# Mixture-of-experts results sent by plain scatter to slots of their own and summed at the end, instead of scatter-added into the output

## The edit

Each token's row now carries, in its four last columns, slot numbers in place of the token number: twice the token number, plus one for each group that the token chose ahead of the column's group. The kernel reads the column of a tile's own group (`slots`: compare, multiply, reduce, copy on VectorE, in place of one copy) and so gets a row of a new DRAM tensor `yr` for each of the token's two results. An R job's result is sent there by an indirect DMA without an addition, without bounds check, and without the wait for the stored output. Nothing is stored to the output until the end: once all sends have landed, `load_pair` reads both results of 256 tokens at a time (16 loads of 512 KB) into a ring of six buffers, `combine` adds them on VectorE to the rows in SBUF (two additions of 128x512 for each load), and `store` writes the output, 512 KB for each of eight blocks. The order of jobs changes too: seven S jobs, the nineteen R jobs, then the last S job; and `begin` runs ahead of an S job's first item instead of after its last one.

```diff
--- before.py
+++ after.py
@@ -995,13 +995,14 @@
 
             pool.memset(half[:, :], -0.5).then_inc(s_half, 1)
             pool.wait_ge(s_half, 1)
-            numbers(t["token"][:, :], [[P, NT]], 0, 1)
+            numbers(t["token2"][:, :], [[2 * P, NT]], 0, 2)
             numbers(r["first_row"], [[0, QT], [T, NG]], 0, 0)
             link(pool.memset(r["every"], 1.0))
             link(pool.tensor_copy(r["earlier"], r["every"]))
             link(pool.affine_select(out=r["earlier"], in_=r["earlier"], compare_op=ALU.is_gt, fill=0.0,
                                     base=0, pattern=[[1, P]], channel_multiplier=-1))
             numbers(r["steps8"], [[BW, NB]], 0, 0)
+            numbers(t["group4"][:, :], [[1, NG]], 0, 0)
             numbers(r["tile_no"], [[1, NTILES]], 0, 0)
             numbers(r["tile_16"], [[E, NTILES]], 0, 0)
             link(pool.memset(r["upto4"], 1.0))
@@ -1242,7 +1243,10 @@
     yield dve.tensor_scalar(wsum, wsum, RSCALE, None, ALU.mult)
     xe = t["xe"][:, g * QT:(g + 1) * QT, :]
     dve.tensor_tensor(xe[:, :, D:D + E], score, wsum.unsqueeze(2).broadcast_to([P, QT, E]), ALU.mult)
-    yield dve.tensor_copy(xe[:, :, D + E:XW], t["token"][:, g * QT:(g + 1) * QT].unsqueeze(2).broadcast_to([P, QT, XW - D - E]))
+    slots = xe[:, :, D + E:XW]
+    yield dve.tensor_copy(slots[:, :, 0], t["token2"][:, g * QT:(g + 1) * QT])
+    for k in range(1, NG):
+        yield dve.tensor_tensor(slots[:, :, k], slots[:, :, k - 1], mask[:, :, k - 1], ALU.add)
 
 
 def count_places(pe, t, g, out):
@@ -1313,11 +1317,14 @@
                                     t["xe"][:, n, :], None).then_inc(t["s_sent"], 16)
 
 
+FIRST_S = 7
+HALVES = 2 * NB
 
 
 def experts(nc, t, d, project_sync, project_scalar, project_gpsimd, project_vector, project_tensor):
 
-    jobs = [("S", b) for b in range(NB)] + [("R", r) for r in range(NTILES)]
+    jobs = [("S", b) for b in range(FIRST_S)] + [("R", r) for r in range(NTILES)] \
+        + [("S", b) for b in range(FIRST_S, NB)]
     job_of = {job: q for q, job in enumerate(jobs)}
     items, ends = [], []
     for q, (kind, x) in enumerate(jobs):
@@ -1326,6 +1333,8 @@
         ends.append(len(items))
     item_of = {(q, k): it for it, (q, k, last) in enumerate(items)}
     tile_items = [it for it, (q, k, last) in enumerate(items) if jobs[q][0] == "R"]
+
+    final = len(jobs) - 1
 
     weighed_at = {("R", q + 1): 1 for q in range(len(jobs) - 1) if jobs[q + 1][0] == "R"}
     uses = [("L", 0), ("T", 0)]
@@ -1358,7 +1367,12 @@
         wst = sb("wst", [P, 2 * 2 * WU], F32R)
         wup = wst[:, 0:8 * NS * I].rearrange("p (a b n) -> p a b n", a=2, b=2)
         wdn = wst[:, 8 * NS * I:4 * WU].rearrange("p (a b n) -> p a b n", a=2, b=2)
-        xb_of = [xb] * (NB - 1) + [yo[:, 1, :, :]]
+        yab = [cwb[:, 0:2, :], cwb[:, 2:4, :]]
+        yab += [wst[:, i * 4 * D:(i + 1) * 4 * D].bitcast(F32).rearrange("p (i n) -> p i n", i=2) for i in range(3)]
+        yab += [yo[:, 0, :, :].rearrange("p i n -> p (i n)").rearrange("p (i n) -> p i n", i=2)]
+        ring = len(yab)
+        pick = sb("pick", [P, TPB, NG], F32)
+        slot = sb("slot", [P, 2, TPB], F32)
         idt = sb("idt", [P, 4, TPB], I32)
         tp = ctx.enter_context(nc.psum_tensor("tpe", [P, NS, BW], F32))
         hg = [ctx.enter_context(nc.psum_tensor(f"hg{i}", [P, BW], F32)) for i in range(2)]
@@ -1367,13 +1381,13 @@
         counted = tp[:, 0, 0:2 * QT * NG]
 
         s_xs, s_xb, s_cws = sem("tile_in"), sem("block_in"), sem("cw_out")
-        s_xb7 = sem("last_block_in")
         s_cwb = [sem(f"cw_in{k}") for k in range(EPG)]
+        s_yab = [sem(f"pair_in{i}") for i in range(6)]
         s_sc, s_out, s_took = sem("rows_out"), sem("block_out"), sem("block_taken")
         s_tp, s_tpf, s_hi = sem("turned"), sem("turned_read"), sem("high")
         s_u, s_d, s_sg, s_pr, s_ahi, s_act = sem("up"), sem("down"), sem("silu"), sem("product"), sem("act_high"), sem("act_low")
-        s_cu, s_z, s_idt = sem("weighted_up"), sem("results_taken"), sem("tokens_taken")
-        s_wu, s_wd, s_gx, s_pre = sem("up_copied"), sem("down_copied"), sem("gated"), sem("started")
+        s_cu, s_z, s_pick, s_slot, s_idt = sem("weighted_up"), sem("z_ready"), sem("picked"), sem("slot_sum"), sem("slots")
+        s_wu, s_wd, s_gx, s_pre, s_ab, s_sum = sem("up_copied"), sem("down_copied"), sem("gated"), sem("started"), sem("pair_a"), sem("summed")
 
         s_route, s_mask, s_table = sem("router_chain"), sem("chosen"), sem("table_ready")
         s_sig, s_x1, s_rows = t["s_sig"], t["s_x1"], t["s_rows"]
@@ -1394,14 +1408,15 @@
                 need = needs(sp)
 
                 def load_block(b):
-                    if b < NB - 1:
-                        need("pre", s_pre, b)
-                    sp.dma_start(xb_of[b], d["x1"][b].rearrange("p (i c) -> p i c", c=D)
-                                 ).then_inc(s_xb if b < NB - 1 else s_xb7, 16)
+                    need("pre", s_pre, b)
+                    if b == FIRST_S:
+                        need("tp", s_tp, written[("C", job_of[("R", NTILES - 1)])])
+                        need("idt", s_idt, NTILES)
+                    sp.dma_start(xb, d["x1"][b].rearrange("p (i c) -> p i c", c=D)).then_inc(s_xb, 16)
 
                 def load_tile(r):
                     if r == 0:
-                        need("pre", s_pre, NB - 1)
+                        need("pre", s_pre, FIRST_S)
                         need("sent", t["s_sent"], 16 * TG * NT)
                     else:
                         need("tp", s_tp, written[("C", job_of[("R", r - 1)])])
@@ -1422,27 +1437,36 @@
                         src = d["cwt"][k:E * NTILES - EPG + k + 1, :][bass.ds(row, 1), :]
                         sp.dma_start(cwb[:, k, :], src.broadcast_to([P, BW])).then_inc(s_cwb[k], 16)
 
+                def load_pair(h):
+                    need("sc", s_sc, 16 * TPB * NTILES)
+                    need("cu", s_cu, EPG * NTILES)
+                    need("d", s_d, ends[job_of[("R", NTILES - 1)]])
+                    need("sum", s_sum, h - ring + 1)
+                    sp.dma_start(yab[h % ring], d["yr"][BW * h:BW * (h + 1), :].rearrange(
+                        "(i p k) c -> p i (k c)", p=P, k=2)).then_inc(s_yab[h % ring], 16)
+
                 def store(b):
-                    need("took", s_took, b + 1)
+                    need("sum", s_sum, 2 * b + 2)
                     sp.dma_start(d["out"][TPB * b:TPB * b + TPB, :, :].rearrange("i p c -> p i c"),
                                  xe[:, TPB * b:TPB * b + TPB, 0:D]).then_inc(s_out, 16)
 
                 need("sig", s_sig, 2)
                 for b in range(NB):
                     need(f"x1{b}", s_x1[b], 16)
-                load_block(NB - 1)
-                for b in range(NB - 1):
+                for b in range(FIRST_S):
                     load_block(b)
-                    if b >= 2:
-                        store(b - 2)
                 need("table", s_table, 1)
                 load_tile(0)
                 for r in range(NTILES):
                     weights(r)
-                    if r == 0:
-                        for b in range(NB - 3, NB):
-                            store(b)
-                need("sc", s_sc, 16 * TPB * NTILES)
+                for b in range(FIRST_S, NB):
+                    load_block(b)
+                for h in range(ring):
+                    load_pair(h)
+                for b in range(NB):
+                    for h in range(2 * b + ring, min(2 * b + ring + 2, HALVES)):
+                        load_pair(h)
+                    store(b)
                 need("out", s_out, 16 * NB)
 
             @block.gpsimd
@@ -1474,10 +1498,8 @@
                     need("sc", s_sc, 16 * TPB * r)
                     need("z", s_z, 2 * r + i // 2 + 1)
                     need("idt", s_idt, r + 1)
-                    need("out", s_out, 16 * NB)
-                    pool.indirect_dma_start(d["out_rows"], bass.IndirectOffsetOnAxis(ap=idt[:, r % 4, i:i + 1], axis=0),
-                                            yo[:, r % 2, i, :], None, bounds_check=T - 1, oob_is_err=False,
-                                            compute_op=ALU.add).then_inc(s_sc, 16)
+                    pool.indirect_dma_start(d["yr"], bass.IndirectOffsetOnAxis(ap=idt[:, r % 4, i:i + 1], axis=0),
+                                            yo[:, r % 2, i, :], None).then_inc(s_sc, 16)
 
                 need("rows", s_rows, 2)
                 scatter(pool, t, d, 1)
@@ -1631,7 +1653,6 @@
                             high(q + 1)
                     if weighed_at.get(("R", q + 1)) == k:
                         weights(q + 1)
-                collect(len(jobs) - 1)
 
             @block.vector
             def _(dve):
@@ -1647,11 +1668,20 @@
                                                 ALU.subtract)
                     ins.then_inc(s_tpf, 1)
 
-                def tokens(r):
+                def slots(r):
```

(40 more changed lines are left out.)

## The computation

```python
h = _layernorm(x) * (1 + ca) + sa
x = x + ga * _L0_attn_ref(h, Wq, Wk, Wv, Wu, bu)
h = _layernorm(x) * (1 + cb) + sb
# the feed-forward part, for each token n
_, gidx = top_k(g_scores, 2)                 # 2 of the 4 groups
_, topk_idx = top_k(masked, 4)               # 4 experts in these groups
hg = jnp.einsum('nh,eih->nei', xf, Wg)
hu = jnp.einsum('nh,eih->nei', xf, Wu)
act = jax.nn.silu(hg) * hu
y = jnp.einsum('nei,ne,ehi->nh', act, cw, Wd)
shared = jax.nn.silu(xf @ Ws_g.T) * (xf @ Ws_u.T) @ Ws_d.T
y = y + shared
x = x + gb * (h + y)
```

## The kernel as it stood

| | |
|---|---|
| median of 3 runs | 2207.78 us (2204.06 to 2212.8) |
| the profiled execution | 2207.78 us, span 2206.0 us |
| PE busy | 2061.7 us (93%) |
| DVE busy | 1693.4 us (77%) |
| ACT busy | 1433.2 us (65%) |
| POOL busy | 578.3 us (26%) |
| DMA mean rate over the span | 77 GB/s |
| mean granted TensorE clock | 0.956 |

### One profiled run, no edit

How to read it: one execution, slowest core, us unless ns; L and a number is a source line. 1 busy time by engine, 2 the same in 40 slices (tenths; PEclk the granted TensorE clock), 3 DMA queues, 4 the chain that set the end, 5 groups by cost and what they waited for, 6 DMA issues and landing times. The chain is left out here.

```text
span 2206.0 us, 44494 instructions
## 1 busy us (share of the span) xinstructions
PE 2061.7 (93%) x17787; PEld 1095.9 (50%) x17787; DVE 1693.4 (77%) x2102; ACT 1433.2 (65%) x2797; POOL 578.3 (26%) x827
## 2 busy tenths in 40 slices
PE   7899999999999999999999999999988597999996
PEld 5343333334444444344444433333337486888886
DVE  7688886999999878899999988876628674555553
ACT  5256765778888877678888888888755132344432
POOL 2021110110111111111110100000025563777777
PEclk9699987999999999999999999999979598999999
DMA  6442310111611111441121111000019253555552
GB/s 235 116 83 51 66 37 20 57 57 43 105 58 46 60 41 44 84 75 46 58 70 36 53 49 32 11 1 2 2 55 343 103 183 122 120 117 124 119 124 53
DMA packets 127634, 170.88 MB, mean 77 GB/s; under 512 B 17745, under 2 KB 97106, under 8 KB 126658
## 3 DMA queue, kind: packets, MB, share of 16 engines
q1 hardware_dynamic: 111424, 146.07, 23.8%
q0 software_dynamic: 14016, 17.45, 4.4%
q10 hardware_dynamic: 1986, 4.51, 0.5%
HBM read 91.53 MB, written 77.60 MB: 77 GB/s over the span
## 5 line engine op out<-in xcount | busy, mean ns | idle before, releaser
L848 DVE TENSOR_REDUCE mx<-S 128x2 f32<-128x1024 f32 (+3 forms) x1152 | 1281.7, 1134 | 224.3 <-PE S L744 146.6
L824 ACT ACTIVATE prob<-ST 128x512 f32<-128x512 f32 (+3 forms) x2304 | 1168.6, 559 | 335.8 <-PE ST L765 289.9
L791 PE MATMUL O<-prob,V 128*17 128x256 f32 (+1 forms) x8704 | 678.9, 385 | 0.2 <-POOL prob L713 0.2
L744 PE MATMUL S<-K,Q 48*128 48x512 f32 (+3 forms) x2304 | 562.0, 485 | 25.4 <-DVE mx L848 19.1
L765 PE MATMUL ST<-Q,K 49*128 49x512 f32 (+3 forms) x2304 | 488.4, 420 | 37.3 <-ACT prob L824 31.7
L744 PEld LDWEIGHTS S<-K,Q 48*128 48x128 f32 x2304 | 219.2, 187 | 457.7 <-issue 290.5
L713 POOL TENSOR_SCALAR_AFFINE_SELECT prob<-prob 128x512 f32<-128x512 f32 x128 | 81.2, 635 | 1048.1 <-ACT prob L824 1048.1
L765 PEld LDWEIGHTS ST<-Q,K 49*128 49x128 f32 x2304 | 220.3, 187 | 146.0 <-ACT prob L824 105.1
L791 PEld LDWEIGHTS O<-prob,V 128*17 128x17 f32 x8704 | 145.0, 95 | 281.4 <-issue 272.0
L1622 ACT ACTIVATE sg<-hg 128x512 f32<-128x512 f32 x92 | 55.0, 598 | 160.4 <-PE hu L1550 160.4
L1478 POOL DMA_INDIRECT out<-yo,idt x76 | 122.3, 1609 | 21.4 <-issue 19.0
(11 more groups left out here) (231 smaller groups left out, 1867.8 us busy)
## 6 DMA issues: line engine op xcount, KB each, us to landing
cwb<-cwt SPq DMA_DIRECT2D x76, 256.0 KB, 3.9
lists<-wbd SPq DMA_DIRECT2D x132, 138.0 KB, 2.3
Q<-qs SPq DMA_DIRECT2D x192, 64.0 KB, 2.4
xs<-lists SPq DMA_DIRECT2D x19, 552.0 KB, 3.8
K<-ks SPq DMA_DIRECT2D x18, 512.0 KB, 9.3
wraw<-in_wcat SPq DMA_DIRECT2D x54, 128.0 KB, 2.1
whi_parts<-wcut SPq DMA_DIRECT2D x54, 128.0 KB, 2.1
wlo_parts<-wcut SPq DMA_DIRECT2D x54, 128.0 KB, 2.0
```

What stands on the lines that cost most here:

```text
L744: ins = pe.matmul(out[:, ab, 0:w], Q[g, n % QR, p, r * P:(r + 1) * P], K[G % 2][g, p, c * BW:c * BW + w], start=True, stop=not diag)
L791: ins = pe.matmul(O[32 * a:32 * a + VC, c0:c1], V[:, G, k, VC * a:VC * (a + 1)], prob[:, s % NP, a, c0:c1], start=s in FIRST and h == 0, s ...
L824: act.activation(prob[:, s % NP, 2 * p + ab, c0:BW], ST[i % ST_BANKS][:, c0:BW], ACT.Exp).then_inc(s_exp, 1)
L848: dve.tensor_reduce(mx[:, n % 2, a:a + step + 1:step, c], S[slot % S_RING][:, :, 0:w], AX_X, ALU.max).then_inc(s_free, 1)
```

## Timing with the edit

Slower: a run takes 1.1% more time than it did.

The changed kernel takes 2228.55 us (median of 20 runs, 2214.07 to 2252.04), the kernel before 2205.92 us (median of 20 runs, 2185.33 to 2227.95). The ratio is 1.0108 with a 95% interval of 1.0084 to 1.0133: about 24 us slower by the ratio, between 18.5 and 29.3, and 22.6 us by the two medians. The profiled execution took 2223.75 us with a span of 2222.0 us.

The account below looks back on a forecast made before the run. TensorE was taken to pace the R jobs, so the change is paid in a new DMA-bound tail: start near 2207 plus 39 gives a span of 2246, and 2 us above it 2248 us, expected between 2233 and 2267.

Parts of the forecast that it names:

- The main cause: End of kernel: after all sends land, 8.4 MB of loads and 4.2 MB of stores form a tail of 36 to 41 us.
- Nothing gained among the R jobs: R-job stage: TensorE busy 50.00 of 50 us sets the pace; lighter sends give nothing, extra VectorE operations fit idle time.
- Nothing gained in front: Before the R jobs: the first waits for the list scatter, landing at 1828.2; leaving output stores may free 1 or 2 us.
- The last S job hidden beside the sends: After the R jobs: its two items take 8.4 us of TensorE but run beside the last sends.
- Where the tail starts: End of the sends: last issue ends at 2201.5, delayed about 3 us, so all have landed near 2207.
- the S job's up product: End of the R jobs: queued ahead of the last down product, it delays the last sends by about 3 us.
- How long the tail is: After the last landing: 12.6 MB take 31 us at 407 GB/s or 36 at 350, plus about 5 us for the ends.
- VectorE's additions: In the tail: 32 additions of 0.683 us, 22 us in all, hidden behind the loads and stores.
- the tail's two terms: End of kernel: the tail's start near 2207 and its length of 39 us, giving a span end near 2246.

## Review

### Why the prediction missed the size

**The main cause, foreseen.** The output can only be formed after the last result of an expert has landed, and then 8.4 MB of results are read and 4.2 MB of output stored with TensorE idle. In the trace of the changed kernel this tail lasts 34.9 us (2187.09 to 2222.0) at about 394 GB/s. With the loads and additions taken out, and nothing else, the tail fell to 14.2 us, in which the output is stored, and the kernel took 2203.6 us, 0.999 (0.9947 to 1.0033) of the kernel before. Before the change the stores ran during the S jobs and the first R jobs, and the sum was made by the sends themselves in the DMA, so neither stood at the end.

**Nothing gained among the R jobs: right.** The forecast said that TensorE paces them, so that lighter sends give nothing there and three small VectorE operations in place of one cost nothing. TensorE is busy for 50.00 of 50 us in both traces, and from the copy of the first R tile's result to that of the eighteenth it is 307.2 us before and 307.1 us after.

**Nothing gained in front: right within what single traces can tell.** The forecast said that the first R job waits for the scatter to the lists however many S jobs stand before it. From the first scatter DMA to the first R tile it is 107.5 us before and 107.6 us after, and TensorE's wait for that tile grew from 8.2 to 16.4 us: the S job's 8 us became idle time. Over six traces (the two kernels and four variants) this stretch took 107.5, 109.2 and 108.2 us with all eight S jobs in front and 107.6, 103.4 and 103.6 us with seven, so a gain of a few us is neither shown nor excluded.

**The last S job hidden beside the sends: right.** Its last matmul ends at 2186.0, ahead of the last landing at 2187.1. With all S jobs put first again, and the rest of the change kept, the stretch from the last tile's copy to the end was 42.6 us against 43.0.

**Where the tail starts: too late by 7.4 us, the step that failed.** The forecast had all sends landed near 2207 in before's count of time, which is 373.9 us after the first R tile; the measured start is 366.6 us after it (2187.09 - 1820.52). It took before's last adding send as it stands, with its issue ended at 2201.5, added 3 us for the S job's up product, and the rest up to 2207 is a landing of 2.5 us. Four parts make up the 7.4 us.

- The sends did not keep their pace, 3.6 us. From the last tile's copy to the last landing it is 11.6 us before and 8.1 us after. Without the addition a send takes 0.97 us of GpSimd instead of 1.56, and the previous tile's sends have landed before the last tile's result is ready (the first send follows the copy's start by 1.3 us instead of 3.4). With only the addition taken out of the sends of the kernel before, the same stretch fell to 7.4 us. The forecast called lighter sends worthless among the R jobs, which holds, and did not count them at the end, where they are on the chain.
- The first R tile's result came 33.7 us after the tile was turned instead of 35.6, 1.9 us. With the change kept but all S jobs in front it came after 37.6 us, and in the two other runs with seven S jobs in front after 34.3 and 34.4 us. So it goes with the order of jobs; why is open.
- The landing was added to the end of the last send's issue (1.54 us long), but it counts from the issue's start: before's last send starts at 2199.95 and has landed 2.7 us later, at 2202.65 and not near 2204, 1.4 us.
- The up product delayed the last tile's copy by 2.5 us where 3 were forecast (17.6 us after the eighteenth copy instead of 15.1), 0.5 us. This term was right.

**How long the tail is: 39 us forecast, 34.9 measured.** The forecast took 31 to 36 us for 12.6 MB and 5 us of latency and last store. At 394 GB/s the bytes take 31.9 us, and 3.0 us are left for both ends. The Trainium skill, DMA: Bandwidth & Descriptors, section "Where 436 GB/s comes from", lets the memory side bind at about 358 GB/s for transfers between HBM and SBUF, and forms that figure as half of a memory stack's bandwidth, one of two cores. The 394 GB/s of this tail, with one core at work, is above that, and the measurement decides. VectorE's additions stay hidden as forecast, but narrowly: with half the bytes loaded the tail took 27.6 us with VectorE busy for 4.86 of 5 us.

**What is left open.** The start and the length of the tail explain 11.5 us of the miss: cut at the first R tile, the change costs 28.6 us (401.5 against 372.9) where 40 were forecast. The timed difference of the medians is 22.6 us, with 18.5 to 29.3 us by the ratio's interval, so 28.6 lies inside but near its end. The other 6 us, if they are real, lie in the stages in front, which the forecast took as unchanged. Those end anywhere within 15 us: the first scatter DMA starts at 1725.6 and 1720.1 us in two traces with before's code for them and at 1711.0 to 1716.8 us in four traces with the change. The granted clock goes with it (0.92 against 0.99 from 100 to 400 us in the two main traces). Over whole executions too the time follows the mean granted clock: 0.01 less goes with about 17 us more, over 21 executions of the changed kernel and over 13 of the kernel before. The mean clock was 0.9555 and 0.9568. Behind the first scatter DMA, the idle tail above all, the changed kernel should have lost 0.005 against before, by the clocks of the two traces; it lost 0.001. By this estimate its front ran at the higher clock by 0.004 of the whole, worth some 6 us. Whether that is chance or comes of the change is not shown; the spread of the executions leaves both possible, and no run was made on it. So the time came out at 2228.55 us, just below the range that began at 2233: the tail's two terms were 11.5 us too high, and the rest is the front, which no term of the forecast covered. At 1.1% the loss is also below the 2% from which a change is called slower here, and the forecast had given "same" a chance of 0.03.

### What to carry to other kernels

Work that is taken out of a DMA (an addition at the destination) and made a pass of its own costs its bytes once more at full DMA rate, and it costs all of them when it can only start after the last result: 8.4 MB read back and 4.2 MB stored were 35 us of idle TensorE here. Lighter sends gave nothing while TensorE set the pace, and 3.6 us at the end, where the last sends are on the chain. A change that is worth nothing in the steady part has so to be priced again where the pipeline runs out. When the start of a new tail is forecast from the end of an old one, count the landing of the last transfer from the start of its issue, and give the changed operations their new pace.

### What the runs showed of the hardware

- An indirect DMA of 128 rows of 1 KB costs GpSimd a median of 1.56 us with an addition at the destination and 0.98 us without, and lands in a median of 3.9 us against 2.4 us. The bounds check was kept in both.
- Loads with 2 KB contiguous for each token mixed with stores in rows of 1 KB ran at about 394 GB/s; the stores alone at 346 and 328 GB/s.
- While the DMA engines were full at about 394 GB/s, a load of 512 KB on the chain took 7.83 and 9.96 us from issue to landing; the first, into an empty queue, took 3.90 us.
- The mean granted clock of an execution and its time went together: 0.01 less clock with about 17 us more, in kernels of about 2200 us.
